# Second expert stage of an eight-stage hybrid network: its table, pad rows and second matrices made and loaded in the tail of the rotary attention

## The edit

The table, the pads and the load of the second matrices leave `routed_experts`. In `rope_attention` the queue loads the second matrices (2 MB) into the buffer `second`, which is that stage's `prod` until the last rotation has read it, at slot 64. GpSimd writes the zeros, counts and ids at slot 65 into parts of the tile `rot`, after the last copies out of it have landed; the queue stores seven pad tiles at slot 66. TensorE counts the tokens of all experts right behind the ranks of the last batch. VectorE makes the table after its last slot, and the queue stores the other eight pad tiles. `own` and `at` are tiles that outlive the stage. `routed_experts` opens with the block loop, and its load of the second bias (512 KB) stands behind the loads of the first block.

```diff
@@ class TokenRouter @@
+        blocks = T + experts - 1
+        self.own, self.at = sb("own", [1, blocks], mybir.dt.int32), sb("at", [1, blocks], mybir.dt.int32)
@@ def routed_experts: sync @@
-                sp.dma_start(w2T[:].rearrange("p e c d -> p (e c d)"), kept.w2).then_inc(sg["w2_in"], 16)
-                sp.dma_start(b2_wide[:], b2.partition_broadcast(P)).then_inc(sg["bias_loaded"], 16)
-                sp.wait_ge(sg["consts"], NCONST)
-                for n in range(E - 1):
-                    sp.dma_start(rows[E * ROOM + n * P:E * ROOM + (n + 1) * P, :], pad_row[:, E + n, :]).then_inc(sg["padded"], 16)
-                sp.wait_ge(sg["padded"], 16 * (E - 1))
-                sp.wait_ge(sg["pad_at_done"], 1)
...
-                for e in range(E):
-                    sp.dma_start(rows[bass.ds(pads[e], P), :], pad_row[:, e, :]).then_inc(sg["padded"], 16)
-                sp.wait_ge(sg["padded"], 16 * (2 * E - 1))
-                sp.wait_ge(sg["table_done"], 2)
                 for i in range(NBLK):
...
+                    if i == 0:
+                        sp.dma_start(b2_wide[:], b2.partition_broadcast(P)).then_inc(sg["bias_loaded"], 16)
@@ def routed_experts: gpsimd, tensor, vector @@
-                ms(upto[:], 1.0).then_inc(sg["consts"], 1)
-                ms(pad_row[:], 0.0).then_inc(sg["consts"], 1)
...
-                for b in range(NB):
-                    last = nc.tensor.matmul(ps_c[:, 0:E], kept.onesb[:], kept.chosen_sum[:, b, :], start=(b == 0), stop=(b == NB - 1))
...
-                nc.vector.tensor_copy(count[:], ps_c[:, 0:E]).then_inc(sg["count_done"], 1)
...
-                dve.wait_ge(sg["table_done"], 2)
-                dve.wait_ge(sg["bias_loaded"], 16)
...
+                        if i == 0:
+                            dve.wait_ge(sg["bias_loaded"], 16)
                         dve.wait_ge(sg["y_in"], i + 1)
@@ def rope_attention @@
-        prod = sb("prod", [P, 2, 4, S])
+        prod = second[:].rearrange("p (o x c) -> p o x c", o=2, x=4)
         rot = sb("rot", [P, 2, 2, 2, S])
+        pad_row = rot[:, 0].rearrange("p o x c -> p (o x c)")[:, 0:(2 * E - 1) * ROW].rearrange("p (n r) -> p n r", r=ROW)
+        spare = rot[0:1, 1].rearrange("p o x c -> p (o x c)")
...
+    LOAD, BLANK, PAD = QUADS, QUADS + 1, QUADS + 2
...
@@ rope_attention: sync @@
+                    if (k, j) == (LOAD, 0):
+                        sp.wait_ge(sg["rotated"], 4 * QUADS)
+                        sp.dma_start(second[:], kept.w2).then_inc(sg["second_in"], 16)
+                    if (k, j) == (PAD, 0):
+                        sp.wait_ge(sg["blanks"], NBLANK)
+                        for n in range(E - 1):
+                            sp.dma_start(kept.rows[E * ROOM + n * P:E * ROOM + (n + 1) * P, :], pad_row[:, E + n, :]).then_inc(sg["padded"], 16)
...
                 slots(body)
+                sp.wait_ge(sg["pad_at_done"], 1)
...
+                for e in range(E):
+                    sp.dma_start(kept.rows[bass.ds(pads[e], P), :], pad_row[:, e, :]).then_inc(sg["padded"], 16)
+                sp.wait_ge(sg["padded"], 16 * (2 * E - 1))
+                sp.wait_ge(sg["second_in"], 16)
+                sp.wait_ge(sg["table_done"], 2)
                 for i in range(2):
                     sp.wait_ge(sent[i], 8 * T)
@@ rope_attention: gpsimd @@
+                    if (k, j) == (BLANK, 1):
+                        moved(pool, QUADS - 2)
+                        moved(pool, QUADS - 1)
+                        nc.gpsimd.memset(pad_row, 0.0).then_inc(sg["blanks"], 1)
+                        nc.gpsimd.memset(upto, 1.0).then_inc(sg["blanks"], 1)
+                    if (k, j) == (BLANK, 5):
+                        pool.wait_ge(sg["blanks"], 2)
...
@@ rope_attention: tensor @@
+                def total_of_each():
+
+                    pe.wait_ge(sg["exp_done"], 2 * TC * PAIRS)
+                    for n in range(NB):
+                        last = nc.tensor.matmul(ps_s[0][:, 0:E], kept.onesb[:], kept.chosen_sum[:, n, :], start=(n == 0), stop=(n == NB - 1))
+                    last.then_inc(sg["counted"], 1)
...
                         rank(routed(RANK), out)
+                        if routed(RANK) == NB - 1:
+                            total_of_each()
@@ rope_attention: vector, behind slots(body) @@
+                dve.wait_ge(sg["blanks"], NBLANK)
+                dve.wait_ge(sg["counted"], 1)
+                nc.vector.tensor_copy(count, ps_s[0][0:1, 0:E]).then_inc(sg["count_done"], 1)
...
+                nc.vector.tensor_copy(pad_at, pad_f).then_inc(sg["pad_at_done"], 1)
...
+                nc.vector.scalar_tensor_tensor(at_i[:], first, -float(P), at_f, ALU.mult, ALU.add).then_inc(sg["table_done"], 1)
+                dve.wait_ge(sg["table_done"], 2)
@@ def build @@
+        pair = ExitStack()
+        second = pair.enter_context(nc.sbuf_tensor("experts_second", [P, kept.E * kept.H], F32))
```

More of the change, by code:

```diff
@@ L982, in _, with routed_experts @@
                 dve.wait_ge(sg["alpha_done"], NQ)
-def routed_experts(core, name, made, kept, b2):
+def routed_experts(core, name, made, kept, b2, second):
     nc, X = core.nc, core.X
@@ L991, in routed_experts @@
     HC = H // P
-    TOKENS = NB * S
     NBLK = T + E - 1
     HS, OUTS, OWN = 8, 4, 4
-    rows, back, alpha, region = kept.rows, made.back, made.alpha, kept.region
+    rows, back, alpha, own_i, at_i = kept.rows, made.back, made.alpha, kept.own, kept.at
     with ExitStack() as ctx:
@@ L1000, in routed_experts @@
         bank = [ctx.enter_context(nc.psum_tensor(f"{name}_bank{i}", [P, 512], F32)) for i in range(8)]
-        w2T, b2_wide = sb("w2T", [P, E, HC, D]), sb("b2_wide", [P, E, D])
+        w2T, b2_wide = second[:].rearrange("p (e c d) -> p e c d", e=E, c=HC), sb("b2_wide", [P, E, D])
         b1T = kept.b1T
[L1003 to L1010, removed]
         hs, hT = sb("hs", [P, HS, ROW]), sb("hT", [P, 2, P])
@@ L1014, in routed_experts @@
         ysb = sb("ysb", [P, OUTS, D])
-        names = ("w2_in", "bias_loaded", "consts", "padded", "counted", "count_done", "pad_done", "pad_at_done", "alpha_done",
-                 "fill_done", "nblk_done", "run_done", "ends_done", "passed_done", "owner_done", "gone_done", "first_done", "at_f_done", "table_done",
-                 "h_turned", "hT_ready", "hidden", "act_done", "actT_ready", "y_in", "y_done")
+        names = ("bias_loaded", "alpha_done", "h_turned", "hT_ready", "hidden", "act_done", "actT_ready", "y_in", "y_done")
         sg = {n: sem(n) for n in names}
@@ L1021, in routed_experts @@
         y_out = [sem(f"y_out{i}") for i in range(OUTS)]
-        ps_c, ps_t, ps_h, ps_y = bank[4], bank[0:2], bank[2:4], bank[6:8]
-        NCONST = 7
+        ps_t, ps_h, ps_y = bank[0:2], bank[2:4], bank[6:8]
         turn = lambda i, ring: 16 * (i // ring + 1)
@@ L1060, in _ @@
             def _(pool):
-                ms, io = nc.gpsimd.memset, nc.gpsimd.iota
-                ms(upto[:], 1.0).then_inc(sg["consts"], 1)
-                ms(pad_row[:], 0.0).then_inc(sg["consts"], 1)
[L1064 to L1070, removed]
                 for i in range(NBLK):
@@ L1077, in _ @@
             def _(pe):
-                for b in range(NB):
-                    last = nc.tensor.matmul(ps_c[:, 0:E], kept.onesb[:], kept.chosen_sum[:, b, :], start=(b == 0), stop=(b == NB - 1))
-                last.then_inc(sg["counted"], 1)
-                pe.wait_ge(sg["w2_in"], 16)
-                pe.wait_ge(sg["table_done"], 2)
                 for s in range(NBLK + 3):
@@ L1137, in _ @@
[L1137 to L1154, removed]
@@ L1155, in _ @@
-                nc.vector.scalar_tensor_tensor(at_f[:], owner[:], float(ROOM), blk_row[:], ALU.mult, ALU.add).then_inc(sg["at_f_done"], 1)
-                dve.wait_ge(sg["first_done"], 1)
-                dve.wait_ge(sg["at_f_done"], 1)
-                nc.vector.scalar_tensor_tensor(at_i[:], first[:], -float(P), at_f[:], ALU.mult, ALU.add).then_inc(sg["table_done"], 1)
-                dve.wait_ge(sg["table_done"], 2)
-                dve.wait_ge(sg["bias_loaded"], 16)
                 for s in range(NBLK + 3):
@@ L2631, in _, with rope_attention @@
                 nc.gpsimd.tensor_tensor(rs[:], msq[:], half[:], ALU.pow).then_inc(pw, 1)
-def rope_attention(core, name, made, kept, Wq, Wk, Wv, Wo, bo, cos_in, sin_in):
+def rope_attention(core, name, made, kept, second, Wq, Wk, Wv, Wo, bo, cos_in, sin_in):
     nc, X = core.nc, core.X
@@ L2653, in rope_attention @@
     E, ROOM, ROW = kept.E, kept.ROOM, kept.ROW
+    I32 = mybir.dt.int32
+    TOKENS, NBLK = NB * S, NB * TC + E - 1
+    LOAD, BLANK, PAD = QUADS, QUADS + 1, QUADS + 2
     STATS, NORM, CHOOSE, RANK, SLOT, SEND = 7, 8, 9, 10, 11, 13
@@ L2669, in rope_attention, with row @@
         xn, xT = sb("xn", [P, TC, D]), sb("xT", [P, 2, S])
-        prod = sb("prod", [P, 2, 4, S])
+        prod = second[:].rearrange("p (o x c) -> p o x c", o=2, x=4)
         raw = prod[:, :, 0:2, :].rearrange("p o x c -> p o (x c)")
```

(75 more changed lines are left out.)

8 lines of the change are left out of this document (removed).

## What the kernel has to compute

```python
x = x + _L0_attn_b_ref(_layernorm(x), Wq, Wk, Wv, Wo, bo)        # rotary attention, 16 heads of 64
x = x + _L0_ffn_ref(_layernorm(x), centroids, gamma, beta, W1, b1, W2, b2)

def _L0_ffn_ref(x, centroids, gamma, beta, W1, b1, W2, b2):      # E = 8 experts, F = 512
    feats = x.reshape(-1, 128)
    expert = argmax(feats @ centroids.T, axis=1)                 # one expert for each token
    alpha = sigmoid(sum(feats * centroids[expert]))
    y = feats + relu(h @ W1[expert].T + b1[expert]) @ W2[expert].T + b2[expert]   # h: normed, gamma, beta
    return alpha * y + (1 - alpha) * feats
```

## The kernel as it stood

| what | before |
|---|---|
| time, median of 3 (us) | 3940.33 (3937.98 to 3950.24) |
| time of the profiled execution (us) | 3944.43 |
| its span (us) | 3942.7 |
| mean granted TensorE clock | 0.923 |
| busy: TensorE, VectorE, ScalarE, GpSimd (us) | 3455.3, 2757.4, 2286.2, 2169.0 |
| share of 16 DMA engines, hardware queue | 25.0% |
| DMA traffic (MB) | 254.32 |

### One profiled run, no edit

The page is one execution under the profiler, slowest core; times in us unless marked ns, Lnnn a source line. Parts: engine busy times, 40 slices in busy tenths (PEclk is TensorE's granted clock), DMA queues, the critical chain, the costliest instruction groups (busy, mean ns, idle before and its releaser), DMA issues. The chain is left out here.

```text
span 3942.7 us, 89530 instructions
## 1 busy us (share of the span) xinstructions
PE 3455.3 (88%) x30494; PEld 2111.7 (54%) x30494; DVE 2757.4 (70%) x7236; ACT 2286.2 (58%) x5520; POOL 2169.0 (55%) x2263
## 2 busy tenths in 40 slices
PE   5999999985695999999999999995958885987678
PEld 1333333325592566566566566563946774775456
DVE  6888888856454778878888888873437884655565
ACT  2777777763243666666666666662436671864367
POOL 3333333315544777888887888874422332754275
PEclk7999999995697999999999999997979997987879
DMA  5434334413452222222222222222633332110001
GB/s 100 61 59 60 60 60 62 62 17 101 137 193 67 48 55 50 51 56 55 53 57 51 51 57 51 50 55 75 199 92 81 89 82 43 44 45 5 0 1 44
DMA packets 414451, 254.32 MB, mean 65 GB/s; under 512 B 251418, under 2 KB 340434, under 8 KB 412722
## 3 DMA queue, kind: packets, MB, share of 16 engines
q1 hardware_dynamic: 403316, 226.43, 25.0%
q0 software_dynamic: 10688, 22.17, 1.8%
HBM read 91.61 MB, written 45.94 MB: 35 GB/s over the span
## 5 line engine op out<-in xcount | busy, mean ns | idle before, releaser
L2799 POOL TENSOR_TENSOR ra_prob<-ra_prob,ra_inverse 128x256 f32<-128x256 f32 (+3 forms) x512 | 631.1, 1255 | 250.5 <-DVE ra_inverse L3098 249.3
L2577 DVE TENSOR_REDUCE ca_mx<-ca_ps_s 128x2 f32<-128x1024 f32 x512 | 600.6, 1211 | 120.4 <-PE ca_ps_s L2449 120.2
L3012 ACT ACTIVATE ra_prob<-ra_ps_s,ra_low 128x128 f32<-128x128 f32 (+3 forms) x1024 | 533.6, 532 | 228.5 <-DVE ra_low L3078 225.8
L2514 ACT ACTIVATE ca_pT<-ca_ps_p 128x512 f32<-128x512 f32 x1024 | 544.9, 600 | 204.6 <-PE ca_ps_p L2459 203.1
L3078 DVE CUSTOM_DVE_ANT_0 ra_ps_s<-ra_ps_s,ra_mask 128x128 f32<-128x128 f32 (+3 forms) x1024 | 479.9, 510 | 44.1 <-PE ra_ps_s L2954 43.8
L2449 PE MATMUL ca_ps_s<-ca_kst,ca_qst 128*128 128x512 bf16 x1024 | 393.0, 389 | 24.4 <-DMA ca_kst<-ca_bounce 10.9
L2459 PE MATMUL ca_ps_p<-ca_qst,ca_kst 128*128 128x512 bf16 x1024 | 386.7, 383 | 5.5 <-ACT ca_pT L2514 4.2
L3018 ACT COPY ra_probT<-ra_ps_t 128x512 f32<-128x512 f32 x384 | 227.2, 592 | 254.2 <-PE ra_ps_t L2866 254.2
L2866 PE MATMUL ra_ps_t<-ident,ra_prob 128*128 128x128 f32 x2560 | 350.1, 276 | 3.3 <-ACT ra_probT L3018 2.1
L2954 PE MATMUL ra_ps_s<-ra_kz,ra_qz 64*128 64x128 f32 (+3 forms) x2048 | 348.1, 458 | 3.8 <-DMA ra_kz<-ra_rot 2.9
L2792 POOL TENSOR_TENSOR ra_rot<-ra_prod 128x512 f32<-128x512 f32 x256 | 320.6, 1273 | 40.6 <-DVE ra_prod L3087 40.6
(11 more groups left out here) (491 smaller groups left out, 7278.5 us busy)
## 6 DMA issues: line engine op xcount, KB each, us to landing
ra_qz<-ra_rot SPq DMA_DIRECT2D x512, 64.0 KB, 2.0
ra_kz<-ra_rot SPq DMA_DIRECT2D x512, 64.0 KB, 2.0
moe_w_own<-moe_w1T SPq DMA_DIRECT2D x71, 256.0 KB
moe_w_own<-router_w SPq DMA_DIRECT2D x71, 256.0 KB
ca_kst<-ca_bounce SPq DMA_DIRECT2D x256, 64.0 KB
ca_bounce<-ca_thirds SPq DMA_DIRECT2D x192, 64.0 KB
ca_qst<-ca_bounce SPq DMA_DIRECT2D x64, 192.0 KB
moe_hs<-moe_rows SPq DMA_DIRECT2D x71, 66.0 KB, 2.1
```

The lines of the kernel that those rows point to most:

```text
L2514: nc.scalar.activation(pT[:, (NS * hp + u) % PRING, :], ps_p[n % NP][:], ACT.Exp).then_inc(sg["drained"], 1)
L2577: nc.vector.tensor_reduce(mx[:, hm % 2, 2 * j:2 * j + 2], ps_s[m % 2][:].rearrange("p (b k) -> p b k", b=2), AX.X, ALU.max)\
L2799: nc.gpsimd.tensor_tensor(at, at, inverse[:, n % PROB, 2 * tile:2 * tile + 2].unsqueeze(2).broadcast_to([P, 2, keys]), ALU.mult)\
L3012: nc.scalar.activation(prob[:, n % PROB, tile, head, 0:keys], part(n, tile)[:, head, :], ACT.Exp, bias=low[:, n % PROB, at:at + 1], scale= ...
```

## Forecast, written ahead of the run

No engine limits the border of the two stages; a serial chain on the queue does. 17.9 - 2 - 0.5 = 15.4 us less, 3940.3 - 15.4 = 3924.9 us; predicted 3925 us, range 3919 to 3932.

## On the chip

New time over old: 0.9961, so close to no change.

The kernel takes 3927.70 us after the change (median of 7, 3922.60 to 3930.39) against 3945.62 us before (median of 7, 3935.64 to 3950.24). The ratio is 0.9961, 95% interval 0.9951 to 0.9972: 15.4 us less, between 11 and 19. (The two medians are 17.9 us apart, the means, 3943.2 and 3927.4, 15.8. The median before is also 5 us above that of its first three executions, so the ratio is what to read.)

A forecast was written before the change was run, and what follows sets the result against it.

The forecast's parts named there:

- the table as a link of the chain: At the expert stage's opening, the table was counted among the serial steps making up 19.0 us before the first row load.
- the remainder of 1.1 us: At the expert stage's opening, reading table entries into registers must stay, leaving about 1.1 us before the first load.
- what makes the tail longer: In attention's tail, eight pad stores (3.97 us issue, 1.7 us landing) beside GpSimd's last scatters; 0.5 us charged.
- 17.9 us of opening won: At the border of the stages, the opening to the first row load shrinks from 19.0 to about 1.1 us.
- The later second bias, 2 us given back: In the expert stage, the 512 KB load between block 0's and block 1's loads takes some 2.1 us; 2 charged.
- A longer attention tail, 0.5 us: At attention's end, eight pad stores beside GpSimd's last scatters move the end by at most 1 us; 0.5 charged.
- The 2048 KB load is free in the tail: In attention's tail, loading the second matrices falls where rotated tiles no longer move, and costs nothing.
- TensorE's start at half clock stays, and no longer slow stretch follows: At the expert stage's start, TensorE begins at half clock as before (0.52 until 2755 us), having idled over 10 us.
- The feared case: In the expert stage, half clock persists, the next 45 us take up to twice as long, near 3965 us; slower: 0.03.

## Afterwards

### Why the prediction was right

The forecast was 3925 us from 3940.33 us, a ratio of 0.9961; measured was 0.9961 (0.9951 to 0.9972), and 0.9957 (0.9943 to 0.9971) in a second set. It came from a sum of 17.9 us won, 2 and 0.5 given back; the traces show 17.8 won, and given back 1.7 between the first row load and the last scatter and 0.6 in the attention's tail, 15.5 in all. Each is within 0.3 us of its term. That the ratio agrees to the fourth digit is luck: its interval is 4 us wide on either side. The absolute time, 3927.70 us, came 2.8 us above the forecast. Three steps of the reasoning behind the terms were wrong, and are named below: the table as a link of the chain, the remainder of 1.1 us, and what makes the tail longer.

**Main cause.** The expert stage opened with a serial chain on the DMA queue: second matrices, seven pads behind them, eight pads at addresses read from a count, their landing. TensorE stood idle through nearly all of it, and the stage behind it is full (TensorE 43.97 of 45 us), so most of what its removal saves is kept: 15.5 of 17.8 us. The opening to the first row load fell from 19.0 to 1.25 us, and the distance from attention's last slot computation to the expert stage's last scatter from 179.9 to 164.4 us. Two intermediate kernels take the chain apart: with the second matrices alone moved the opening took 14.5 us; with these, GpSimd's blanks and the seven pads moved (and the second bias behind block 0) 10.0 us; with the count, the table and the eight pads moved as well 1.25 us. Taken away in this order, the matrices are worth 4.5 us of opening, blanks and seven pads 4.5, the counted pads 8.8. The prediction had the table in this chain too, and there it was wrong: VectorE finished it at 2735.7 us, 3.8 us before the first counted pad was issued, and with table and counted pads put back it was ready 3.4 us ahead of the first row load. What the prediction didn't name is GpSimd's blanks, for which the queue waited until 2.8 us behind the opening.

**17.9 us of opening won.** Right: 17.8. The remainder that has to stay, reading the table into registers, was put at 1.1 us and was 1.25. But 1.1 doesn't follow from the figures given for it: from 2743.44 us, the end of the last pads' issue, and 1.7 us to land, 0.8 us is left before the load at 2745.93 us. That 1.1 came nearer is luck.

**The later second bias, 2 us given back.** Right in mechanism; in size right at the start, and perhaps high at the end: moving that load behind the fourth block brought block 0's products from 6.3 back to 4.3 us behind the first row load, but only 0.9 to 1.7 us were left at the last scatter, where unchanged code spreads by about 1 us.

**A longer attention tail, 0.5 us.** Right in size, and wrong in what was looked at. From the last slot computation to the opening it is 11.57 to 11.69 us in the four profiles where the table stands in the expert stage, 12.18 to 12.19 in the four where it stands in the tail, 0.5 to 0.6 more. The charge was for the eight pads' own issue and landing. The trace shows it elsewhere: GpSimd's last two scatter issues take 1.08 and 1.34 us beside these stores, not 0.96 each, so that the last ends 5.69 us behind that computation and not 5.19. From its end to the opening it is 6.50 us with these stores and 6.38 us in the kernel before. So 0.5 us are the slower scatters, and only 0.1 us is anything else.

**The 2048 KB load is free in the tail.** Right: from an instruction of the attention beside the load's issue to its last slot computation it is 52.73 to 52.75 us in all eight profiles, six with that load and two without. TensorE is busy 22.30 us from 2665 to 2690 us with and without it, and the DMA share there only goes from 0.02 to 0.21.

**TensorE's start at half clock stays, and no longer slow stretch follows.** Right: the granted clock is 0.51 in the eight microseconds from 2731 us and 1.00 in the 45 behind them, against 0.52 and 1.00. The feared case, half clock through the next 45 us, did not come. (Its price was put near 3965 us; 45 us that take twice as long add up to 45 us to the forecast, 3970 us.)

**What was missed besides** is how the parts combine. I expected the second matrices, put back alone, to cost 8 to 9 us; they cost 3.2 to 4.0 (ratio 0.9968), because their load and the first block's own loads both start at the opening. Moved alone they won 3.4 us of 15.5, because blanks and pads ran beside them. A duration in the chain is not its worth: 8.3 us of load were worth 3.2 to 4.0.

**What stays open.** With table and counted pads put back the kernel measured 1.0001 once and 0.9984 the other time, where its traces put 9.4 to 9.6 us back and so say 0.9985. Code that the change doesn't touch spreads enough for that (1042.5 to 1052.1 us behind the last scatter over eight profiles, and 7.1 us ahead of the attention's last slot computation), but no profile shows one of the long executions of the first time, and why they were so many isn't known. Blanks and seven pads were never moved alone.

### What to carry to other kernels

When a stage opens with engines idle, write down what its first useful load waits for and move the whole chain into the tail of the stage before, where queue and idle engines have room. Price a part by a kernel in which it alone is moved, not by its duration: what runs beside it comes to light when it is gone. Here the matrices alone won 3.4 us and all the rest without them 11.5, together 15.5. Buffers of the old stage that have been read for the last time are a place for it. For an effect of 0.1 to 0.4% in a long kernel, measure between two fixed points of the trace around the change: they repeated within 0.8 us in two pairs of profiles, while whole executions spread over 10.

### What the runs showed of the hardware

Addresses that the queue reads from SBUF don't come at once: 1.9 us passed from the moment when eight addresses stood there to the first store that used one, both in the attention's tail and with the table put back, and about 1.25 us from a stage's opening to the first load, with sixteen table entries read in between. In the kernel before, where the addresses had long been ready, it was about 0.8 us from the end of the wait for the seven pads (2733.2 + 5.5 = 2738.7 us) to the first store at 2739.47 us, with the same eight read in it. So reading eight registers isn't the whole of the 1.9 us; what the rest is isn't known.

GpSimd's last scatter issues of the attention took 1.07 to 1.08 and 1.34 us in the four profiles where the eight pads' issue and VectorE's table stand beside them, against 0.95 to 0.96 us for the same instructions in the other four. The two scatters just ahead run beside VectorE's table too, but before the first pad's issue (2719.05 us in the kernel after), and took 0.96 us. That points to the stores; neither neighbour was taken away alone.

The granted clock of unchanged code differs between executions. Over the 150 us behind the expert stage it was 0.76 to 0.81 in the eight profiles. The lowest, 0.76, goes with the longest rest of the kernel (1052.1 us), but three profiles with 0.80 took 1042.5, 1046.3 and 1047.5 us, so this clock alone doesn't explain the length.
